# A last mixture of experts computed by gathered blocks of tokens, and moved DVE steps in two pipelines

## What was changed

The last mixture is computed as the first one is. The routing steps of `s1_dve` and two groups of matmuls of `s1_pe` become helpers (`route_dve`, `ranks_pe`, `slots_pe`) that both mixtures call. SyncE writes XN to DRAM, loads gate and up weights of a block as one tensor of 128 x 704 (360 KB) and the down weights as 88 x 512 (180 KB), in three buffers; GpSimd gathers into six buffers and scatters; the 23 blocks are turned, multiplied, gated (176 wide, unpadded), turned again and multiplied down; at the end the two results of every token are read back and added with their shares, and X is stored tile by tile instead of in halves. The memsets of padding on GpSimd go away. In the pipeline over rows `divide` of an odd half moves into its own window, between the two halves of `quantise`, `normalise` moves ahead and `maxima` is first; in the grouped attention `rotate_keys` moves from behind `middle` of step 1 of four to step 2, ahead of `divide`, and `divide` then comes ahead of `rotate_queries` there.

```diff
@@ -1467,10 +1476,12 @@
             dve.wait_ge(c_cb, 1)
             for w in WINDOWS:
                 k, odd = divmod(w, 2)
-                if 0 <= w - 1 < HALVES:
-                    divide(w - 1)
                 if 0 <= w + 1 < HALVES:
                     maxima(w + 1)
+                if odd and 0 <= k + 2 < B:
+                    normalise(k + 2)
+                if odd and 0 <= w - 1 < HALVES:
+                    divide(w - 1)
                 if 0 <= w < HALVES:
                     copy_probs(w)
                 if not odd:
@@ -1486,14 +1497,15 @@
                         bias(k + 2)
                         values(k + 2)
                 else:
-                    if 0 <= k + 2 < B:
-                        normalise(k + 2)
                     if 0 <= k - 2 < B:
                         quantise(k - 2, 0)
+                    if 0 <= w < HALVES:
+                        divide(w)
+                    if 0 <= k - 2 < B:
                         quantise(k - 2, 1)
                 if 2 <= w + 6 < B:
                     routed_row(dve, w + 6)
-            return divide, add, quantise, feed, apply
+            return add, quantise, feed, apply
 
         def s23_pool(pool):
             def rms(n):
@@ -2186,7 +2198,7 @@
             out_squares(B - 1)
 
         def s47_dve(dve, last_rows):
-            divide2, add2, quantise, feed, apply = last_rows
+            add2, quantise, feed, apply = last_rows
 
...
@@ -2464,13 +2475,14 @@
                 early(NM + m)
                 if b > 0 and g == 1:
                     normalise(b - 1)
+                if b + 1 < B and g == 2:
+                    rotate_keys(b + 1)
+                    divide(m + 1)
                 if m + 3 < NM:
                     rotate_queries(m + 3)
-                if m + 1 < NM:
+                if m + 1 < NM and not (b + 1 < B and g == 2):
                     divide(m + 1)
                 middle(NM + m)
-                if b + 1 < B and g == 1:
-                    rotate_keys(b + 1)
                 if b > 0 and g == 0:
                     hidden(b - 1)
                 late(NM + m)
@@ -2540,9 +2552,6 @@
                 if b + 1 < B and g == 0:
                     key_rms(b + 1)
                 variance(NM + m)
-                if m == 4:
-                    pool.wait_ge(e_y, B)
-                    s8_pool0(pool)
             out_rms(B - 1)
 
...
+        i_w1 = [ir1.view([128, KD, 2 * I3]) for _ in range(3)]
+        i_w2 = [ir1.view([IC, 2, D]) for _ in range(3)]
+        i_si, i_hs = ([ir1.view([128, I3]) for _ in range(2)] for _ in range(2))
+        i_hT = [ir1.view([IC, 2, 128]) for _ in range(2)]
+        i_xg = xg + [ir1.view([128, D]) for _ in range(2)]
...
+            def weights1(j, e):
+                sp.dma_start(i_w1[j % 3].rearrange("p k n -> p (k n)"),
+                             i_wgu[bass.ds(e, 1)].rearrange("a p n -> p (a n)")).then_inc(i_w[j % 3], 16)
+
+            def weights2(j, e):
+                sp.dma_start(i_w2[j % 3].rearrange("p c d -> p (c d)"),
+                             i_wd[bass.ds(e, 1)].rearrange("a p n -> p (a n)")).then_inc(i_w[j % 3], 16)
+
             sp.dma_start(i_gs, i_gate.rearrange("(k p) e -> p k e", p=128)).then_inc(i_ld, 16)
+            for b in range(B):
+                sp.wait_ge(xn_ready, 8 * B + b + 1)
+                sp.dma_start(XD[128 * b:128 * b + 128, :], XN[:, b, :]).then_inc(i_xd, 16)
+            sp.dma_start(part, b_part).then_inc(m_ld, 16)
+            sp.dma_start(steps, rows(b_steps)).then_inc(m_ld, 16)
+            sp.wait_ge(cst_p, 6)
+            sp.wait_ge(i_pos, IPOS0 + 8)
+            for j in range(NB):
+                e = sp.value_load(eb[0:1, j:j + 1], min_val=0, max_val=NE - 1)
+                if j >= 3:
+                    sp.wait_ge(i_up, j - 2)
+                weights1(j, e)
+                if j >= 3:
+                    sp.wait_ge(i_dn, j - 2)
+                weights2(j, e)
+            sp.wait_ge(b_sc, 32 * NB)
+            for b in range(B):
+                sp.dma_start(G2[:, b], YD[0:2 * NT, :].rearrange("(w b p) d -> b p w d", w=2, p=128)[b]).then_inc(
+                    b_ga[b // 2][0], 16)
+            for b in range(B):
+                sp.wait_ge(i_add, IADD0 + 2 * b + 2)
+                sp.dma_start(out[b], X[:, b, :]).then_inc(ld_x, 16)
+            sp.wait_ge(ld_x, 16 + 16 * B)
 
         def s8_pe(pe):
...
             logits_pe(pe, 8, i_gs, (i_ld, 16), i_lg, i_lgT, i_lt)
+            pe.wait_ge(g_step, 21)
+            ranks_pe(pe, i_rank)
+            pe.wait_ge(cst_p, 6)
+            pe.wait_ge(i_pos, IPOS0 + 13)
+            slots_pe(pe, i_rank)
+
+            def turn(j):
+                pe.wait_ge(i_xs[j % NG], IXS0[j % NG] + 16 * (j // NG) + 16)
+                if j >= 2:
+                    pe.wait_ge(i_xt, IXT0 + j - 1)
+                for k in range(KD):
+                    m = pe.transpose(P[:, 4 + j % 2, k * 128:k * 128 + 128], i_xg[j % NG][:, k * 128:k * 128 + 128],
+                                     idf[:, :])
+                m.then_inc(i_tr, 1)
+
+            def up(j):
+                pe.wait_ge(i_w[j % 3], 32 * (j // 3) + 32)
+                pe.wait_ge(i_xt, IXT0 + j + 1)
+                if j < 2:
+                    pe.wait_ge(i_pos, IPOS0 + 23)
+                else:
+                    pe.wait_ge(i_a, j - 1)
+                for k in range(KD):
+                    m = pe.matmul(P[:, j % 2, 0:2 * I3], xgT[j % 2][:, k, :], i_w1[j % 3][:, k, :], start=(k == 0),
+                                  stop=(k == KD - 1))
+                m.then_inc(i_up, 1)
+
+            def turn_hidden(j):
+                pe.wait_ge(i_a, j + 1)
+                if j >= 2:
+                    pe.wait_ge(i_hc, IHC0 + j - 1)
                 for c in range(2):
+                    m = pe.transpose(P[0:IC, 2 + j % 2, c * 128:c * 128 + 128], i_hs[j % 2][:, c * IC:c * IC + IC], idf[:, :])
+                m.then_inc(i_th, 1)
+
+            def down(j):
+                pe.wait_ge(i_hc, IHC0 + j + 1)
+                if j >= 2:
+                    pe.wait_ge(i_y, IY0 + j - 1)
+                for c in range(2):
+                    m = pe.matmul(P[:, 6 + j % 2, 0:D], i_hT[j % 2][:, c, :], i_w2[j % 3][:, c, :], start=(c == 0),
+                                  stop=(c == 1))
+                m.then_inc(i_dn, 1)
+
+            turn(0)
+            turn(1)
+            up(0)
+            turn(2)
+            up(1)
+            turn_hidden(0)
+            for j in range(NB):
+                if j + 3 < NB:
+                    turn(j + 3)
+                if j + 2 < NB:
+                    up(j + 2)
+                if j + 1 < NB:
+                    turn_hidden(j + 1)
+                down(j)
...
+            def gate(j):
+                act.wait_ge(i_up, j + 1)
+                if j >= 2:
+                    act.wait_ge(i_a, j - 1)
+                act.activation(i_si[j % 2], P[:, j % 2, 0:I3], ACT.Silu).then_inc(i_sl, 1)
+
+            def copy_hidden(j):
+                act.wait_ge(i_th, ITH0 + j + 1)
+                if j >= 2:
+                    act.wait_ge(i_dn, j - 1)
+                act.activation(i_hT[j % 2].rearrange("p c t -> p (c t)"), P[0:IC, 2 + j % 2, 0:256],
+                               ACT.Copy).then_inc(i_hc, 1)
+
+            gate(0)
+            gate(1)
+            copy_hidden(0)
+            for j in range(NB):
+                if j + 2 < NB:
+                    gate(j + 2)
+                if j + 1 < NB:
+                    copy_hidden(j + 1)
...
-            gates(dve, 1, True, True)
+            gates(dve, 1, True, True, sel)
+            route_dve(dve, i_pos, IPOS0, i_rank, IRANK0, m_ld, 48)
+
+            def turned(j):
+                dve.wait_ge(i_tr, ITR0 + j + 1)
+                if j >= 2:
+                    dve.wait_ge(i_up, j - 1)
+                dve.tensor_copy(xgT[j % 2].rearrange("p k t -> p (k t)"), P[:, 4 + j % 2, 0:D]).then_inc(i_xt, 1)
+
+            def hidden(j):
+                dve.wait_ge(i_sl, j + 1)
+                if j >= 2:
+                    dve.wait_ge(i_th, ITH0 + j - 1)
+                dve.tensor_tensor(i_hs[j % 2], i_si[j % 2], P[:, j % 2, I3:2 * I3], ALU.mult).then_inc(i_a, 1)
+
+            def copy_result(j):
+                dve.wait_ge(i_dn, j + 1)
+                dve.tensor_copy(ysb[j], P[:, 6 + j % 2, 0:D]).then_inc(i_y, 1)
+
+            turned(0)
+            turned(1)
+            hidden(0)
+            turned(2)
+            hidden(1)
+            for j in range(NB):
+                if j > 0:
+                    copy_result(j - 1)
+                if j + 3 < NB:
+                    turned(j + 3)
+                if j + 2 < NB:
+                    hidden(j + 2)
+            copy_result(NB - 1)
+            for b in range(B):
+                signal, at = b_ga[b // 2]
+                dve.wait_ge(signal, at + 64)
+                for w, share in enumerate((wA, wB)):
+                    if w == 1:
```

(132 more changed lines are left out.)

## The program it belongs to

```python
...
        hidden = hidden + attn @ o_w.T
        h2 = rmsnorm(hidden, ffn_norm_w)
        T = B * S
        E = gate_w.shape[0]
        tok = h2.reshape(T, D)
        probs = jax.nn.softmax(tok @ gate_w.T, axis=-1)
        topv, topi = jax.lax.top_k(probs, TOP_K)
        topw = topv / (jnp.sum(topv, axis=-1, keepdims=True) + 1e-09)
        combine = jnp.zeros((T, E), tok.dtype).at[jnp.arange(T)[:, None], topi].set(topw)
        eg = jnp.einsum('td,eid->eti', tok, wg)
        eu = jnp.einsum('td,eid->eti', tok, wu)
        eo = jnp.einsum('eti,edi->etd', jax.nn.silu(eg) * eu, wd)
        moe_out = jnp.einsum('te,etd->td', combine, eo).reshape(B, S, D)
        return hidden + moe_out
```

## The kernel as it stood

| | before |
|---|---|
| median of 3 runs | 1391.89 us (1391.68 to 1394.03) |
| profiled execution | 1390.28 us, span 1388.4 us |
| busy over the span | PE 1207.2 (87%), DVE 716.9 (52%), ACT 514.4 (37%), POOL 276.9 (20%) |
| 480 to 560 us, part of the pipeline over rows | of 80: PE 61.64, DVE 62.52, ACT 46.74, POOL 36.90 |
| 900 to 1100 us, part of the grouped attention | of 200: PE 165.98, DVE 121.38, ACT 92.83, POOL 41.59 |
| 1160 to 1388 us, its end and the last mixture | of 228: PE 212.47, DVE 80.29, ACT 45.97, POOL 6.78 |

### Its profile

One profiled execution on the slowest core, in us unless ns is written; L12 is line 12 of the kernel. 1 busy time (PEld: TensorE's weight loads), 2 busy tenths in 40 slices (PEclk: granted clock), 3 DMA queues, 4 the chain that ended last, 5 costly groups with the idle time before them and its releaser, 6 DMA issues.

```text
span 1388.4 us, 20828 instructions
## 1 busy us (share of the span) xinstructions
PE 1207.2 (87%) x7326; PEld 883.5 (64%) x7342; DVE 716.9 (52%) x1680; ACT 514.4 (37%) x1775; POOL 276.9 (20%) x407
## 2 busy tenths in 40 slices
PE   2788876999986877999999999778888888799998
PEld 1445533999973555888888888555555555455555
DVE  5867735212227787544554545556556666333323
ACT  0255551322314565443333333334444544411110
POOL 5444211223223544200000000112112222000000
PEclk9999996999996998999999999898999999999999
DMA  6433208798940600000000002100100000000110
GB/s 186 139 109 109 65 14 320 281 321 326 334 166 8 243 2 1 26 18 1 1 1 1 1 1 92 61 1 1 32 1 1 1 1 1 1 16 16 31 32 30
DMA packets 54235, 103.88 MB, mean 75 GB/s; under 512 B 7692, under 2 KB 38428, under 8 KB 48220
## 3 DMA queue, kind: packets, MB, share of 16 engines
q1 hardware_dynamic: 48884, 95.24, 20.4%
q0 software_dynamic: 2208, 6.03, 1.2%
q10 hardware_dynamic: 3044, 1.33, 0.4%
HBM read 93.96 MB, written 8.43 MB: 74 GB/s over the span
## 4 chain that ended last, share of the span: by engine, by line
PE 64%; DVE 15%; ACT 8%; issue 6%; DMA 4%; POOL 2%; SPq 0%; ACTq 0%; DVEq 0%; POOLq 0%
PE P L2588 8%; PE P L803 6%; PE P L813 5%; PE P L1718 4%; PE P L1763 4%; PE P L1711 4%; PE P L1727 4%; PE P L2599 3%; ACT big L2115 3%; DVE small L440 2%; PE P L1907 2%; PE P L1856 2%; PE P L1862 2%; PE P L1736 2%; PE P L1751 2%
## 5 line engine op out<-in xcount | busy, mean ns | idle before, releaser
L2588 PE MATMUL P<-XNT,big 128*128 128x512 f32 x256 | 112.5, 593 | 0.4 <-DVE small L2635 0.4
L139 POOL TENSOR_TENSOR lrs<-lve,mhalf 128x1 f32<-128x1 f32 x64 | 36.6, 572 | 368.4 <-DVE lve L130 336.9
L440 DVE TENSOR_REDUCE small<-P 128x2 f32<-128x512 f32 x128 | 83.6, 682 | 41.0 <-PE P L288 40.2
L2026 ACT ACTIVATE big<-P,small 128x128 f32<-128x128 f32 x128 | 45.4, 367 | 145.0 <-DVE small L2204 145.0
L842 ACT ACTIVATE big<-P,big 128x128 f32<-128x128 f32 x184 | 52.6, 369 | 124.7 <-PE P L803 124.7
L510 ACT ACTIVATE big<-P 128x512 f32<-128x512 f32 x128 | 72.5, 597 | 63.1 <-PE P L301 58.1
L803 PE MATMUL P<-big 128*128 128x128 f32 x736 | 87.2, 277 | 0.7 <-DMA big<-b_w 0.7
L803 PEld LDWEIGHTS P<-big 128*128 128x128 f32 x736 | 85.2, 194 | 1.3 <-DMA big<-b_w 1.2
L288 PE MATMUL P<-big 90*128 90x256 bf16 x256 | 56.7, 312 | 31.3 <-DMA big<-scr_qk 16.8
L2588 PEld LDWEIGHTS P<-XNT,big 128*128 128x128 f32 x256 | 48.5, 190 | 55.4 <-issue 54.0
L2343 DVE TENSOR_TENSOR big<-P,big 128x512 f32<-128x512 f32 x40 | 27.6, 690 | 108.2 <-ACT big L2083 108.1
(11 more groups left out here) (375 smaller groups left out, 2766.8 us busy)
## 6 DMA issues: line engine op xcount, KB each, us to landing
big<-b_w SPq DMA_DIRECT2D x23, 1028.0 KB, 8.3
big<-b_w SPq DMA_DIRECT2D x23, 1024.0 KB, 6.2
big<-scr_qk SPq DMA_DIRECT2D x96, 96.0 KB
scr_qk<-big SPq DMA_DIRECT2D x8, 384.0 KB
big<-d_w SPq DMA_DIRECT2D x2, 1024.0 KB, 9.8
big<-moe_y SPq DMA_DIRECT2D x8, 256.0 KB, 4.1
big<-e_wq SPq DMA_DIRECT2D x4, 512.0 KB, 5.9
big<-e_wk SPq DMA_DIRECT2D x4, 512.0 KB, 9.5
```

What stands on the lines that cost most here:

```text
L440: dve.tensor_reduce(negM[:, h, :], P[:, h % 2, :].rearrange("p (c s) -> p c s", c=2), AX.X, ALU.max, negate=True).then_inc(a_max, 1)
L2588: m = pe.matmul(P[:, bank, :], w[u][:, k, 128 * c:128 * c + 128], XNT[:, k, 512 * (q % 2):512 * (q % 2) + 512], start=(k == 0), stop=(k == ...
```

## A guess before measuring

GpSimd's gather and scatter were to bind the routed blocks; routing, first result, blocks and closing sums made 107 us instead of 174.5, 67 less, with 4 more off for moved VectorE steps: 1321 us, 1300 to 1345 for 8 in 10.

## Timing with the edit

The kernel now needs 1.1% less time.

The changed kernel takes 1374.41 us, the median of 4 runs (1372.2 to 1378.2), against 1391.79 us before: a ratio of 0.9885, 95% interval 0.9862 to 0.9909. It is faster, by about 17 us, where 71 were forecast and 1345 was the upper end of the range. The profiled execution took 1372.9 us with a span of 1371.1.

A forecast was written before the change was run, and what follows sets the result against it.

The forecast's parts named there:

- the routed mixture: Last mixture: routing, first result, 23 blocks and closing sums take 107 us instead of the dense 174.5, 67 less.
- the moved VectorE steps: Pipelines with TensorE busy 77 to 83%: may shorten its waits by some 4 us or lengthen them; 4 taken off.
- the 23 blocks: Last mixture's blocks: GpSimd binds at 2.6 us with gather and scatter; 53 us plus 7 for gather waits, 60 in all.
- the pieces around the blocks: Last mixture outside its blocks: 24.7 us routing to first landing, about 4 to first result, 18 after the last scatter.
- the unlikely side: Slower outcome, chance 0.02: gather latency in a loop, TensorE's clock falling while idle, 5.3 us per block; 1396 us.
- the case for slower: Last mixture: looped 6.7 us gather latency and fallen clock give 5.3 us per block, orders cost 10; 1396 us, chance 0.02.
- TensorE's work per block: Last mixture's blocks: about 1.5 us of TensorE each by columns, at 0.22 us per 256-column matmul.
- Routing to the first landed gather: Start of last mixture: routing with TensorE idle, from logits to first gathered block landed, 24.7 us as in the first mixture.
- Landing to first result: Last mixture, from the first gather's landing to the first block's result: about 4 us, an estimate.
- Last scatter to the end: End of last mixture: 6.4 us to the first sum, 16 sums at 0.50 and a store of about 4: 18 us.

The follow-up runs named there:

- the separate signal: Changed kernel with each block's down weights signalling on their own semaphore, awaited only by the down product: 1311.55 us, ratio 0.942 to the kernel before.

## Review

### Why the prediction was wrong

**The direction was right, for another reason than the one given.** The prediction forecast 1321 us: 67 us from the routed mixture and 4 from the moved VectorE steps. Measured were 1374.4. The moved steps alone took the kernel from 1391.1 to 1360.6 us, and the routed mixture then lost 14 of those 31 us. So the forecast had the direction by luck: the part that was to bring nearly all of the gain made the kernel slower. By the terms of the forecast, the 23 blocks took 84 us more than forecast, the moved steps gave 27 more, and the pieces around the blocks took 1 less.

**Main cause of the miss, and of the routed mixture's being slower than the dense one: a block of the routed mixture takes 6.4 us, 7.0 in the steady part, instead of the 2.6 that GpSimd needs, because each block waits for its weights with nothing to hide the load.** The step that failed is the term of the 23 blocks. The prediction named GpSimd's gather and scatter as what binds them, at 2.6 us each, and gave them 60 us up to the last scatter. The trace shows 143.9 (1210.73 to 1354.58 us), with GpSimd idle for 99 us of them. The prediction looked at engines' work per block and at the gather's latency, and put nothing down for the loads of weights, whose loop can be read from the diff:

- The up product waits for a semaphore that both loads of its block, gate and up weights and down weights, count up.
- There are three buffers, and the down weights of block j may be loaded when the down product of block j - 3 is done.
- TensorE's order is down(j - 3), the turning of block j + 1, up(j): up runs two iterations ahead. So the three buffers hide nothing for it.

The loop is then down product, load, up product, turn, down product: 1239.06 to 1246.25 is 7.2 us, of which 2.76 are the load. When the up product waited for its own weights only, with the same loads, buffers and products, the kernel took 1311.6 us instead of 1374.4. That is 63 of the 84 us by which the blocks' term was too small, and it is 49 us less than the dense mixture with the same moved steps (1360.6): routing was worth much of the 67 us forecast, once the loop was open. Of the rest the chain of waits of that run shows a second coupling: SyncE issues loads in order, and the next block's gate and up weights queue behind the wait for a down buffer; a block takes 3.5 us there. No run took this coupling away, so it isn't shown that no further limit stands beside it.

**The clock was left to the unlikely side.** The prediction took TensorE's work at full speed and mentioned a falling clock only in the case for slower. The granted clock was 0.73 over the blocks, where the dense mixture had 1.00. Filling the wait with useless matmuls raised it to 0.98 and made the kernel 32.5 us faster, with the 2.6 us load still waited for: the up product went from 2.7 to 1.45 us. The two costs aren't to be added, since removing the wait by the separate signal brought the clock back to 0.94 as well: the low clock comes from the wait, and it lengthens the work inside the same loop. In the trace of the changed kernel the granted clock was 0.99 in a wait for weights (1246.25 to 1248.80 us) and 0.50 in the up product right behind it. The Trainium skill, page "TensorE: Matmul & The Clock Gate", section "What's actually happening", says that the gate is set by how busy the engine has been recently; the filled wait agrees with it, 0.73 against 0.98.

**TensorE's work per block was mis-read.** It was put at about 1.5 us by a 256-column product at 0.22 us. The chain of the first mixture gives 3.46 us for 16 records, but a product in float32 leaves two records: the profile has 368 for the 8 down products of each of 23 blocks. So one costs 0.43. A block is 0.22 + 1.19 + 0.22 + 0.88 = 2.5 us at full clock (turn, up, turn of the hidden values, down; all in the chain of the run in which the up product waited for its own weights only, where most up products took 1.45), and about twice that at the low one. So TensorE comes close to GpSimd's 2.6 us, where the prediction had it well below.

**The pieces around the blocks were about right in sum, 46.7 us forecast and 45.7 measured, with one of them twice as long as forecast.** Routing to the first landed gather: forecast 24.7 us, measured 1202.21 - 1181.55 = 20.7, since the gather landed in 2.8 us where the first one of the first mixture had needed 6.7. Landing to first result: forecast 4, measured 8.5, with the first two up products at 2.3 us each. Last scatter to the end: forecast 18, measured 1371.1 - 1354.58 = 16.5. With the 143.9 us these are the 189.6 us of the stage.

**The moved steps were mis-sized, 4 us forecast and 31 measured.** The prediction judged them by TensorE's busy share, 77 to 83%, and counted no pass. In the grouped attention `rotate_keys`, VectorE's passes over a row's keys, stood once per row ahead of `copy_out`, the copy of the attention's output that TensorE's next turning (L1862) waits for. The chain of waits of the kernel before shows it so, 1087 to 1092 us, with the keys' passes at L2343 to L2372 and the copy at L2398:

```profile
1088.21 0.68 DVE big L2343
1088.90 0.68 DVE big L2345 x2
...
1089.60 0.70 DVE big L2367
...
1090.32 0.04 DVE big L2372
...
1090.93 0.69 DVE big L2398
...
1091.76 0.64 PE P L1862 x4
```

From the first pass of the keys to the copy it is 1090.93 - 1088.21 = 2.7 us. TensorE's wait that ends with this copy is 2.85 us, and it overlaps all but the first 0.7 us of these passes:

```profile
1091.76 0.63 PE L1862 MATMUL P<-idf,big 128*128 128x128 f32 x4 [2.85 <-DVE big L2398]
```

Five such waits of 2.85 us and one of 3.43 stand between 967 and 1205 us, 17.7 us in all. Where `rotate_keys` alone was moved, the waits for the copy in these places were 0.3 to 0.8 us and six for the keys of 0.5 to 0.6 had come; the stretch from the first row's sum to the last row's fell from 237.9 to 218.6 us, and the kernel to 1365.2, 24 less than before. Taking `divide` ahead alone left it at 1388.5 against 1389.2. Between the first and the last row TensorE's waits for the copy fell from 24.0 to 6.9 us with the whole change, and its clock rose from 0.95 to 0.99, with 7 us less of busy time for the same matmuls (stretch, us, busy us of PE, PEld, DVE, ACT and POOL, granted clock, DMA share, GB/s; before, then after):

```profile
967.00:1205.00 238.00, 203.55 (x890) 136.20 (x902) 137.54 (x299) 114.67 (x527) 46.31 (x83) 0.95 0.02 5
```

```profile
955.00:1173.00 218.00, 196.50 (x890) 129.66 (x902) 137.21 (x299) 114.35 (x527) 45.23 (x77) 0.99 0.02 5
```

TensorE's idle time fell from 238 - 203.6 = 34.4 to 218 - 196.5 = 21.5 us; with the 7 us of busy time these are the 20 us by which this stretch is shorter. With the moves of the grouped attention both made, the same stretch takes 217.9 us, so that the keys are 19.3 of the 20. The 4 us between the gain of the keys alone (24) and of both moves (28, at 1362.9 beside a kernel before at 1391.1 instead of 1389.2) weren't taken apart; single executions differ by more: the last sum of the pipeline over rows began at 564.0 us in the profile of the kernel before and at 557.5 where only the keys had moved, with nothing changed ahead of it.

### What to carry to other kernels

For every buffer that is loaded again, write down who frees it, who waits for it, and how many iterations lie between the two in the consumer's own order; three buffers hide nothing in a pipeline that is skewed by two, when one semaphore stands for parts that are needed and freed at different times. Count the passes of a moved step against the wait next to it in the chain; a busy share near 80% doesn't tell whether the moved step stands in one. When a change takes work from TensorE but leaves it waiting, price what remains at the low clock as well as the high one.

### What the runs showed of the hardware

A kernel with more matmuls ran 32.5 us faster, because they kept the granted clock at 0.98 instead of 0.73. A load of 176 KB, the down weights of a block, took 2.5 to 2.9 us from issue to landing, and loads of the same size took 2.5 us in the last mixture of the kernel before, where the DMA engines were at a share of 0.08; the Trainium skill, page "DMA: Bandwidth & Descriptors", section "Anatomy of one DMA — SWDGE (gpsimd) path", puts the fixed cost at about 2 us, mostly for the receipt of the last byte. That the page's split applies to these loads, which SyncE issued, no run here shows. The first gather of 128 rows landed in 2.8 us in the last mixture and in 6.7 in the first, where loads of 2 MB per block were issued; that these loads are the reason wasn't tried.
